# Three-neighbour sums on VectorE in every second step of a Sobel gradient kernel

### What is the reference?

```python
x = x + _L0_conv_ref(_gn(x), L0_conv_W)        # spectral layer, 32 x 32 modes
x = x + _L1_conv_ref(_gn(x))                   # gradient layer:

pooled = _avg_pool3_same(x)
grad_x = _depthwise3(pooled, kx)               # kx = [[1,0,-1],[2,0,-2],[1,0,-1]]/4
grad_y = _depthwise3(pooled, ky)               # ky = [[1,2,1],[0,0,0],[-1,-2,-1]]/4
return jnp.sqrt(grad_x * grad_x + grad_y * grad_y + EPSILON)
```

### What does the change do?

In even steps, the sums of two neighbours become sums of three, taken in two additions on VectorE: `even` (258 elements a partition, each second pair sum) and, behind the addition of squares, `threes` (516 elements), which reads each pair sum twice and adds the outer neighbour. The row gradient is then made from two shifted windows instead of three in the second direction, so 10 matmuls instead of 12. Odd steps keep pair sums and 12 matmuls.

```diff
+THREES = WB - 2
+EVENS = THREES // 2
+KIND = "rp"
+TAPS = {"p": ([(0, 0), (1, 3)], [(2, 0), (3, 1), (3, 2), (2, 3)]),
+        "r": ([(0, 0), (1, 2)], [(2, 0), (3, 1), (2, 2)])}
+WIDTH = {"p": PAIRS * GROUP, "r": THREES * GROUP}
...
+        even = sb("even", [P, EVENS * GROUP], at=gr)
...
+                self.kind, self.wide = KIND[self.two], slice(0, WIDTH[KIND[self.two]])
...
-                    taps = [[(0, 0), (1, 3)], [(2, 0), (3, 1), (3, 2), (2, 3)]]
-                        todo = [(m, w, part) for m, w in taps[d] for part in (plo, phi)]
+                        todo = [(m, w, part) for m, w in TAPS[s.kind][d] for part in (plo, phi)]
...
-                    A.activation(phi[:, s.two], pr[:, s.two], ACT.Copy).then_inc(hi_done, 1)
+                    A.activation(phi[:, s.two, s.wide], pr[:, s.two, s.wide], ACT.Copy).then_inc(hi_done, 1)
...
                 def pairs(s):
                     dve.wait_ge(x1_done, s.number + 1)
+                    x = x1[:, s.ring]
+                    if s.kind == "p":
+                        V.tensor_tensor(pr[:, s.two], x[:, 0:PAIRS * GROUP], x[:, GROUP:WB * GROUP], ALU.add
+                                        ).then_inc(pairs_done, 1)
+                        return
+                    odd = x[:, GROUP:GROUP + THREES * GROUP].rearrange("p (k h c) -> p k h c", h=2, c=GROUP)
+                    V.tensor_tensor(even[:].rearrange("p (k c) -> p k c", c=GROUP), odd[:, :, 0], odd[:, :, 1], ALU.add
+                                    ).then_inc(even_done, 1)
+
+                def threes(s):
+                    if s.kind == "p":
+                        return
+                    dve.wait_ge(even_done, s.pair + 1)
+                    x = x1[:, s.ring]
+                    outer = bass.AP(x.tensor, x.offset, [list(x.ap[0]), [2 * GROUP, EVENS], [3 * GROUP, 2], [1, GROUP]])
+                    inner = even[:].rearrange("p (k c) -> p k c", c=GROUP)[:, :, None, :].to_broadcast([P, EVENS, 2, GROUP])
+                    V.tensor_tensor(pr[:, s.two, s.wide].rearrange("p (k h c) -> p k h c", h=2, c=GROUP), inner, outer,
+                                    ALU.add).then_inc(pairs_done, 1)
...
                         low_pairs(Step(n, k, g0, j, LAG_LO))
                         pairs(Step(n, k, g0, j))
                         add_squares(Step(n, k, g0, j, LAG_SUM))
+                        threes(Step(n, k, g0, j))
                         result(Step(n, k, g0, j, LAG_OUT))
```

More of the change, by code:

```diff
@@ L667, in gradient_pass @@
         ghost_link = sem("ghost_link")
-        y_done, x1_done, pairs_done = sem("y_done"), sem("x1_done"), sem("pairs_done")
+        y_done, x1_done, pairs_done, even_done = sem("y_done"), sem("x1_done"), sem("pairs_done"), sem("even_done")
         hi_done, lo_done, grad_done = sem("hi_done"), sem("lo_done"), sem("grad_done")
@@ L717, in __init__ @@
                 self.two = (j - lag) % 2
+                self.pair = n * (STEPS // 2) + k * (GROUPS // 2) + g0 // 2 + (j - lag) // 2
+                self.kind, self.wide = KIND[self.two], slice(0, WIDTH[KIND[self.two]])
                 self.variant = 2 if self.strip else VARIANT[k]
@@ L1079, in low_pairs @@
                     need(dve, grad_done, s.number - 1)
-                    V.tensor_tensor(plo[:, s.two], pr[:, s.two], phi[:, s.two].bitcast(F32), ALU.subtract).then_inc(lo_done, 1)
+                    V.tensor_tensor(plo[:, s.two, s.wide], pr[:, s.two, s.wide], phi[:, s.two, s.wide].bitcast(F32),
+                                    ALU.subtract).then_inc(lo_done, 1)
                 def pairs(s):
                     dve.wait_ge(x1_done, s.number + 1)
-                    V.tensor_tensor(pr[:, s.two], x1[:, s.ring, 0:PAIRS * GROUP],
-                                    x1[:, s.ring, GROUP:WB * GROUP], ALU.add).then_inc(pairs_done, 1)
+                    x = x1[:, s.ring]
[15 more added lines that the diff above has]
+                                    ALU.add).then_inc(pairs_done, 1)
                 def add_squares(s):
```

### What does the profiler show before the change?

The page is one execution under the profiler, slowest core; times in us unless marked ns, Lnnn a source line. Parts: engine busy times, 40 slices in busy tenths (PEclk is TensorE's granted clock), DMA queues, the critical chain, the costliest instruction groups (busy, mean ns, idle before and its releaser), DMA issues.

```text
span 4822.8 us, 92360 instructions
## 1 busy us (share of the span) xinstructions
PE 4431.0 (92%) x23882; PEld 3396.0 (70%) x23882; DVE 4381.1 (91%) x8076; ACT 2936.5 (61%) x4554; POOL 829.2 (17%) x1427
## 2 busy tenths in 40 slices
PE   5888886369999999999999999999999999999984
PEld 2333333258888888888888888888888888888863
DVE  6999997569999999999999999999999999999984
ACT  1221213447777777777777777777777777777763
POOL 2000000012222222222222222222222222222100
PEclk9999997579999999999999999999999999999997
DMA  9999993044554444445454444454544444455465
GB/s 323 364 371 355 367 367 128 0 165 159 167 171 164 158 150 150 150 154 171 163 173 157 150 150 150 155 170 161 176 156 149 150 150 155 164 169 173 181 145 91
DMA packets 143873, 882.87 MB, mean 183 GB/s; under 512 B 25633, under 2 KB 34274, under 8 KB 109570
## 3 DMA queue, kind: packets, MB, share of 16 engines
q1 hardware_dynamic: 110306, 836.42, 49.7%
q0 software_dynamic: 33344, 44.37, 3.7%
HBM read 595.35 MB, written 285.35 MB: 183 GB/s over the span
## 4 chain that ended last, share of the span: by engine, by line
PE 73%; DMA 3%; issue 1%; DVE 1%; ACT 0%; SPq 0%; DVEq 0%; POOL 0%; ACTq 0%; POOLq 0%
PE gps L958 58%; PE yps L926 5%; PE yps L927 5%; DMA xb<-x_dram 2%; PE mps L912 1%; PE mps L913 1%; PE mps L927 1%; PE mps L926 1%; DMA out_dram<-xb 1%; DMA stage<-mixed_modes 1%; DVE x L1072 0%; DMA g_t<-mixed_modes 0%; DVE ssum L1093 0%; DVE xb L1100 0%; ACT g_t L999 0%
## 5 line engine op out<-in xcount | busy, mean ns | idle before, releaser
L958 PE MATMUL gps<-plo,hmat 128*128 128x512 f32 x6336 | 2514.0, 397 | 47.6 <-DVE plo L1080 42.7
L958 PE MATMUL gps<-phi,hmat 128*128 128x512 f32 x6336 | 2502.8, 395 | 0.0
L958 PEld LDWEIGHTS gps<-plo,hmat 128*128 128x128 f32 x6336 | 1196.9, 189 | 300.3 <-DVE plo L1080 50.3
L958 PEld LDWEIGHTS gps<-phi,hmat 128*128 128x128 f32 x6336 | 1196.8, 189 | 235.2
L1030 ACT ACTIVATE phi<-pr 128x518 fp32r<-128x518 f32 x1056 | 674.8, 639 | 1019.2 <-PE gps L958 630.8
L1024 ACT ACTIVATE sq<-gps 128x1024 f32<-128x1024 f32 x1056 | 1062.7, 1006 | 0.0
L1016 ACT ACTIVATE mag<-ssum,eps_t,gscale 128x512 f32<-128x512 f32 x1024 | 824.6, 805 | 57.5 <-issue 51.4
L1072 DVE TENSOR_TENSOR x<-xb,yps 128x520 f32<-128x520 f32 x1024 | 708.2, 692 | 63.3 <-issue 35.7
L1100 DVE SCALAR_TENSOR_TENSOR xb<-x,mean,mag 128x512 f32<-128x512 f32 x1024 | 763.2, 745 | 0.0
L1093 DVE TENSOR_TENSOR ssum<-sq 128x512 f32<-128x512 f32 x1056 | 722.2, 684 | 9.7 <-ACT sq L1024 9.5
L1080 DVE TENSOR_TENSOR plo<-pr,phi 128x518 fp32r<-128x518 f32 x1056 | 729.6, 691 | 0.9 <-ACT phi L1030 0.9
(11 more groups left out here) (115 smaller groups left out, 2500.2 us busy)
## 6 DMA issues: line engine op xcount, KB each, us to landing
xa<-x_dram SPq DMA_DIRECT2D x128, 2048.0 KB, 11.0
out_dram<-xb SPq DMA_DIRECT2D x128, 1792.0 KB
xb<-x_dram SPq DMA_DIRECT2D x64, 2080.0 KB, 10.7
xb<-x_dram SPq DMA_DIRECT2D x64, 2048.0 KB, 14.0
stage<-mixed_modes POOLq DMA_DIRECT2D x482, 64.0 KB, 2.9
out_dram<-xb SPq DMA_DIRECT2D x96, 192.0 KB
strip_y<-aside POOLq DMA_DIRECT2D x512, 16.2 KB, 2.9
g_t<-strip_y SPq DMA_DIRECT2D x2, 4160.0 KB, 30.6
```

The source lines that it names most:

```text
L958: last = T.matmul(gps[s.two][:, d], hmat[:, s.variant, m], part[:, s.two, w * GROUP:(w + HALF) * GROUP], start=(i == 0), stop=(i == len(to ...
```

### How fast was the old version?

| What | Before |
|---|---|
| Median of 3 runs | 4821.81 us |
| Profiled execution: its own time, and its span | 4824.51 us, 4822.8 us |
| TensorE (PE) busy | 4431.0 us (92%) |
| VectorE (DVE) busy | 4381.1 us (91%) |
| ScalarE (ACT) busy | 2936.5 us (61%) |
| From 2500 to 3500 us: PE, DVE, ACT busy | 993.45, 945.43, 722.75 us |
| The same stretch: PE matmuls, granted clock | 5081, 1.00 |
| Chain that ended last: share of the gradient matmuls (L958) | 58% |

### Faster or slower?

New time over old: 1.0313, so slower.

The changed kernel takes 4972.2 us (median of 4 runs, 4965.37 to 4976.3) against 4821.47 us (the median of 4 runs of the kernel before, one more than in the table above): a ratio of 1.0313, with a 95% interval of 1.0296 to 1.0331, so 151 us slower.

What follows compares the result with a forecast made beforehand. A VectorE-ScalarE loop of 7.35 us (3.45 + 3.90) was taken to bound, 0.33 us above 7.02 in undisturbed pairs; 528 pairs make 174 us, less some at block borders: 4980 us, in 8 of 10 cases 4890 to 5040.

Steps and rivals of the forecast that it cites:

- TensorE bounds the kernel before and ceases to: Gradient part: TensorE sets the pace at 7.09 us a pair; losing two of 24 512-column matmuls, it falls to some 6.6.
- the loop closes, at 7.35 us: VectorE and ScalarE, even steps: 3.45 us from pr to the waiting sum of squares, plus 3.90 of VectorE work back.
- the signalling from the squares' end: From ScalarE's sq to VectorE's sum of squares: about 0.12 us, on top of 3.33 from pr.
- the term that was mis-sized: VectorE's result operation: 0.66 us to its next start, counted twice in VectorE's pair and once in the loop.
- on this account alone the time would hardly move: VectorE's own work: 6.66 us a pair plus 0.34 for the new addition makes 7.00, against TensorE's 7.09 before.
- the other side that I named: ScalarE gets work early enough, the loop stays open, VectorE alone bounds at 7.00 us: about 4790 us; faster 0.09.
- the late place tightens the loop: Even steps: sums come after the addition of squares, so ScalarE converts later and VectorE, arriving 0.61 us sooner, waits.
- The new addition's length: VectorE, one addition of 258 elements a pair: an estimated 0.34 us, at the rate of the 518-element rows.
- The number of pairs: Gradient part: 528 pairs at 0.33 us each make 174 us; pairs at the borders of blocks hide some.

### Why was the prediction right?

The main cause is a loop between VectorE and ScalarE. In even steps the sums now come behind the addition of squares. ScalarE issues in a fixed order: it rounds these sums, copies a strip, takes a root, and only then makes the squares that VectorE needs one step on. VectorE waits for them, and what it then has to do until the next late sums contains the new addition. The loop takes 7.28 or 7.36 us a pair of steps, 7.32 on the mean, where TensorE had set 7.02 us in undisturbed pairs. With the squares issued ahead of the late sums on ScalarE, and nothing else altered, the changed kernel took 4864.57 us instead of 4972.2: of the 151 us, 108 are the loop (102 by the ratios to the kernel before, 1.0313 and 1.0101, each from runs taken along with it). The other 43 to 49 are VectorE's own work, 7.09 us in an undisturbed pair of that run against TensorE's 7.02.

- That TensorE bounds the kernel before and ceases to: right. Its share of the chain that ended last fell from 73% to 1%, and with the two matmuls put back the changed kernel took 4976.7 us instead of 4972.2, no difference beyond the uncertainty.
- That the loop closes, at 7.35 us: the sum came out, 7.28 and 7.36 us in the trace, but by two errors that cancel, and that is luck. From the late sums to the addition of squares I had 3.45 us and the trace has 3.27 (2032.97 to 2036.24) or 3.34 (2040.26 to 2043.60): the signalling from the squares' end was put at 0.12 us and is 0.03. From there back to the next late sums I had 3.90 us and the trace has 4.02 (2036.24 to 2040.26).
- The cause of the latter is the term that was mis-sized: I gave the result (the root added to `x`) 0.66 us to its next start everywhere. Ahead of the low part of the spectral row it is 0.78 (2036.85 to 2037.63), though ScalarE's part of that row, of 0.39 us, had started at 2036.72 and was over at 2037.11. In the kernel before, the low part waited for ScalarE's part of the row (0.27 us printed), and that covered this.
- So VectorE's own work is 7.09 us a pair in the run whose loop was cut and 7.10 in the one with the first addition alone, not 7.00, and the step that said "on this account alone the time would hardly move" missed. With the first addition alone put into it, its result unused, the kernel before took 4877.8 us, 1.3% more. For the same reason the other side that I named, about 4790 us if the loop did not close, is not there: with the loop cut the time was 4864.57 us, still 1.0% above before.
- That the late place tightens the loop: right, and it needs the addition too. With the pair sums of even steps put behind the addition of squares, and nothing added, the kernel before took 4833.13 us (+0.3%), since that loop is at most 3.34 + 4.02 - 0.34 = 7.02 us, just TensorE's pace. With the second addition put ahead of the addition of squares, directly behind the first, the changed kernel took 4925.39 us: 47 us less, while VectorE stalls 0.12 us more a pair.
- The new addition's length was right: 0.33 to 0.34 us start to start against 0.34. The Trainium skill, "VectorE: DVE Perf Modes", section "The TRN2 errata", gives (N + 151) / 0.96 ns for a float32 addition, found to hold at N of 512 and 2048; for 258 elements that makes an estimate of 426 ns for its duration, and the trace agrees with a mean of 422.
- The number of pairs was too large. 528 pairs at 0.33 us made 174 us, of which I took off some for the borders of blocks and forecast 4980. In the profiled executions 480 pairs lose 0.305 us each, 146.6 us, and the last 48 lose nothing: the last turn has no spectral row of a next turn, and without its low part most pairs take 6.69 to 6.78 us after and 6.66 to 6.89 before.

### What carries over to other kernels?

Before moving work from the busiest engine to the second, add up, start to start, not only each engine's work in a period but also each closed path through two engines in their fixed issue order; here ScalarE was busy 61% of the time and still held VectorE. Where such a path binds, look for work on the slack engine that is issued behind something late without needing it: issuing every second operation on the squares one step earlier was worth 102 to 108 us of the changed kernel's 4972.2. And a producer put later in the order is free only while the loop stays under the pace of the rest, so it must be costed together with the work that is added, not by itself.

### What did the runs show of the hardware that I had not expected?

The printed idle time understates a wait such as that of the addition of squares for ScalarE. In the changed kernel 54.8 us of idle time stand ahead of the addition of squares between 1500 and 4500 us, 0.14 us for each of 406 pairs; cutting the loop shortened the pair by 0.22 us (7.40 to 7.18). A VectorE instruction of 0.69 us lets the next start after 0.61, so the first 0.08 us of a wait lie under it. The Trainium skill, "Perfetto Trace Analysis", section "DVE / Act Engine Instruction", says that the reported end is the acknowledged write, while the next instruction may begin its prefetch once the one before has finished executing; the overlap of 0.08 us in these rows agrees.

VectorE's low part of the spectral row (64x260) started 0.77 to 0.78 us after the result in nearly every pair where it did not wait for ScalarE, against 0.66 for the addition of `y` where that comes next, although the result itself ends only 0.03 us before the low part starts. The operation behind the low part starts 0.46 us after it, while the addition of 258 elements lets the next one start after 0.34. Both the low part and the addition of `y` read PSUM, so PSUM alone does not tell them apart; what does in the kernel is that the low part works on the upper 64 partitions and its neighbours on all 128. No run here isolates the cause.
